# A decoder of two layers: small powers moved from VectorE to GpSimd, and the attention's exponentials split by bank with the products with V one step later

### Which function is being tuned?

```
def _layernorm(x, axis=-1, eps=1e-05):
    m = jnp.mean(x, axis=axis, keepdims=True)
    v = jnp.var(x, axis=axis, keepdims=True)
    return (x - m) / jnp.sqrt(v + eps)

x = _layernorm(x + _L0_attn_ref(...))    # stage 0: 16 heads of 16, RMS norm, rope, causal
x = _layernorm(x + _L0_xattn_ref(...))   # stage 1: two smooth-quantised int8 products
x = _layernorm(x + _L0_ffn_ref(...))     # stage 2: ternary weights, gelu
x = _layernorm(x + _L1_attn_ref(...))    # stage 3: 16 heads, latent K and V, window of 64 and 4 sinks
x = _layernorm(x + _L1_xattn_ref(...))   # stage 4: mixing with a softmax over the context
x = _layernorm(x + _L1_ffn_ref(...))     # stage 5: top 2 of 8 experts
```

```
s = jnp.sqrt(jnp.maximum(amax_x, EPS) / jnp.maximum(amax_w, EPS))
s = jnp.maximum(s, EPS)
xs = x / s
ws = w * s
```

### What does the change do?

**Powers.** GpSimd gets a table of exponents, -0.5 and 0.5. For each pair of batches VectorE raises `variances` after its statistics; GpSimd adds eps and raises to the power -0.5 in two instructions; `norm_apply` on VectorE waits for `rstd_ready`. `norm_factor` is gone. In `smooth_scales` VectorE raises `ratio_ready`, GpSimd raises to the power 0.5 and takes the maximum, and VectorE waits for `root_ready`. The calls of `inverse_deviations` and `smooth_roots` are put between GpSimd's other work.

**Attention.** The three banks have an exponential each, of 128 x 512, with a signal each way. The scores of pass n+1 for a bank wait only for that bank's exponential of pass n. The products with V of pass n-1 now follow the scores of pass n instead of going ahead of them. On ScalarE the copy of the outputs of pass n-1 stands between the second and the third exponential of pass n.

```diff
             alone(pool.memset(unround[:, :], -MAGIC), ones_set)
+            alone(pool.memset(exponents[:, 0, :], -0.5))
+            alone(pool.memset(exponents[:, 1, :], 0.5))
...
+            def inverse_deviations(stage, b):
+
+                n = normed(stage, b) // 2 + 1
+                pool.wait_ge(variances, n)
+                alone(pool.tensor_scalar(va[:, :], mv[:, :, 1], LN_EPS, None, ALU.add))
+                alone(pool.tensor_tensor(rstd[:, :], va[:, :], exponents[:, 0, 0:4], ALU.pow), rstd_ready)
+
+            def smooth_roots(linear, n):
+
+                pool.wait_ge(ratio_ready, linear)
+                alone(pool.tensor_tensor(qs[:, 2, 0:n], qs[:, 0, 0:n], exponents[:, 1, 0:n], ALU.pow))
+                alone(pool.tensor_scalar(qs[:, 1, 0:n], qs[:, 2, 0:n], Q_EPS, None, ALU.max), root_ready)
+
...
+            inverse_deviations(0, 0)
+            inverse_deviations(0, 2)
+            smooth_roots(1, B * DC)
             for b in range(B):
...
                 alone(pool.tensor_tensor(aa[:, b], sg[:, b % 2], hh[:, b % 2, :, D // 2:D], ALU.mult), Q["aa"])
+            smooth_roots(2, B)
+            inverse_deviations(1, 0)
+            inverse_deviations(1, 2)
             residual_bias(2, b2)
+            inverse_deviations(2, 0)
+            inverse_deviations(2, 2)
 
             pool.wait_ge(x_normed, 12)
             alone(pool.memset(Kh[MROW:MROW + 3, :, :, :].rearrange("p a b c -> p (a b c)"), -1.0), krow_set)
 
+            inverse_deviations(3, 0)
+            inverse_deviations(4, 0)
+            inverse_deviations(3, 2)
...
+            inverse_deviations(4, 2)
+            inverse_deviations(5, 0)
+            inverse_deviations(5, 2)
...
+            def exponentials(L, n, j):
+
+                a = A[L]
+                act.wait_ge(a["sT"], 3 * n + j + 1)
+                if n >= 2 and j == 0:
+
+                    act.wait_ge(a["av"], n - 1)
+                nc.scalar.activation(PT[:, n % 2, 512 * j:512 * (j + 1)], bank(3 + j), ACT.Exp, scale=NEG_SCALE)\
+                    .then_inc(a["pT"], 1)
...
                         n = (step - LAG) * NG + g
-                        if n >= 1:
-                            copy_outputs(L, n - 1)
                         if n >= 0:
-
-                            act.wait_ge(a["sT"], n + 1)
-                            if n >= 2:
-
-                                act.wait_ge(a["av"], n - 1)
-                            nc.scalar.activation(PT[:, n % 2, :], PS[:, 3:6, :].rearrange("p a b -> p (a b)"),
-                                                 ACT.Exp, scale=NEG_SCALE).then_inc(a["pT"], 1)
+                            exponentials(L, n, 0)
+                            exponentials(L, n, 1)
+                            if n >= 1:
+                                copy_outputs(L, n - 1)
+                            exponentials(L, n, 2)
...
-                link(ins)
-
-            def norm_factor():
-                link(v.tensor_scalar(va[:, :], mv[:, :, 1], LN_EPS, None, ALU.add))
-                rsqrt(rstd[:, :], va[:, :], nt[:, :])
+                ins.then_inc(variances, 1)
 
             def norm_apply(stage, b):
                 r = sums_of(stage, b)
+                dve.wait_ge(rstd_ready, normed(stage, b) // 2 + 1)
...
-                link(v.tensor_tensor(qs[:, 0, 0:n], amx[:, 0, 0:n], qs[:, 0, 0:n], ALU.mult))
-                rsqrt(qs[:, 1, 0:n], qs[:, 0, 0:n], qs[:, 2, 0:n])
-                link(v.tensor_tensor(qs[:, 1, 0:n], qs[:, 1, 0:n], qs[:, 0, 0:n], ALU.mult))
-                link(v.tensor_scalar(qs[:, 1, 0:n], qs[:, 1, 0:n], Q_EPS, None, ALU.max))
+                v.tensor_tensor(qs[:, 0, 0:n], amx[:, 0, 0:n], qs[:, 0, 0:n], ALU.mult).then_inc(ratio_ready, 1)
+                dve.wait_ge(root_ready, linear)
                 link(v.reciprocal(qs[:, 0, 0:n], qs[:, 1, 0:n]))
...
                 def exp_scores(b, g, n):
                     R = STK + 3
-                    if n >= 1:
-                        pe.wait_ge(a["pT"], n)
-                    else:
+                    if n == 0:
 
                         pe.wait_ge(a["mx"], 2 * (LAG * NG - 1))
                     for j in range(2):
                         bk = 3 + j
+                        if n >= 1:
+                            pe.wait_ge(a["pT"], 3 * (n - 1) + j + 1)
...
+                        last.then_inc(a["sT"], 1)
+                    if n >= 1:
+                        pe.wait_ge(a["pT"], 3 * n)
                     mask(bank(5), slice(5 * P, 6 * P), HG, True)
...
-                    pe.wait_ge(a["pT"], j + 1)
+                    pe.wait_ge(a["pT"], 3 * (j + 1))
...
+                        if n >= 0:
+                            if g == 0:
+
+                                pe.wait_ge(a["mrow"], 48 * (step - LAG + 1))
+                            exp_scores(step - LAG, g, n)
                         if n >= 1:
                             values(n - 1)
-                        if n >= 0:
-                            if g == 0:
-
-                                pe.wait_ge(a["mrow"], 48 * (step - LAG + 1))
-                            exp_scores(step - LAG, g, n)
```

More of the change, by code:

```diff
@@ L265, in post_ln_decoder_two_layers @@
         x_normed = sem("x_normed")
+        variances = sem("variances_of_a_pair")
+        rstd_ready = sem("rstd_ready")
+        ratio_ready = sem("ratio_ready")
+        root_ready = sem("root_ready")
         out_read = sem("out_read")
@@ L1044, in norm_pair @@
                 norm_stats(stage, b)
-                norm_factor()
                 norm_apply(stage, b)
@@ L1266, in attn_back @@
                                     .then_inc(a["mst"], 1)
+                        if L == 0 and step == B + 1 and g == 0:
+                            dve.wait_ge(tern_ready, 2)
                         if L == 0:
@@ L1279, in attn_back @@
                             norm_stats(3 * L, 0)
-                        elif g == 3 and step == LAG + 2:
-                            norm_factor()
                         elif g == 0 and step == LAG + 3:
@@ L1330, in _ @@
             link(channel_maxima(3))
[L1331 removed]
+            smooth_scales(1, B * DC)
             for b in range(B):
@@ L1419, in _ @@
                     norm_stats(1, 2)
-                elif n == 2:
-                    norm_factor()
                 elif n == 3:
@@ L1427, in _ @@
                     norm_stats(2, 0)
-                elif n == FCH + 3:
-                    norm_factor()
                 elif n == FCH + 4:
@@ L1530, in _ @@
                     norm_stats(4, 2)
-                elif n == 3:
-                    norm_factor()
                 elif n == 4:
@@ L1544, in _ @@
                     norm_stats(5, 0)
-                elif n == EC + 3:
-                    norm_factor()
                 elif n == EC + 4:
@@ L1756, in exp_scores @@
                             h = HG * g + 2 * j + i
-                            mm(bank(bk, S, i * S), K_[0:R, b, kv(h), 0:P], Qh[0:R, b, h, :],
-                               start=(causal and i == 0), stop=(not causal and i == 1))
+                            last = mm(bank(bk, S, i * S), K_[0:R, b, kv(h), 0:P], Qh[0:R, b, h, :],
+                                      start=(causal and i == 0), stop=(not causal and i == 1))
                         if causal:
-                            mm(two_heads(bk)[:, :, 0:P], ident16[:, :],
-                               mk[:, 3 * P:4 * P].unsqueeze(1).to_broadcast([P, 2, P]), start=False, stop=True)
+                            last = mm(two_heads(bk)[:, :, 0:P], ident16[:, :],
+                                      mk[:, 3 * P:4 * P].unsqueeze(1).to_broadcast([P, 2, P]), start=False, stop=True)
+                        last.then_inc(a["sT"], 1)
+                    if n >= 1:
+                        pe.wait_ge(a["pT"], 3 * n)
                     mask(bank(5), slice(5 * P, 6 * P), HG, True)
```

10 lines of the change are left out of this document (5 added, 5 removed).

### What does the profiler show before the change?

The page is one execution under the profiler, slowest core; times in us unless marked ns, Lnnn a source line. Parts: engine busy times, 40 slices in busy tenths (PEclk is TensorE's granted clock), DMA queues, the critical chain, the costliest instruction groups (busy, mean ns, idle before and its releaser), DMA issues.

```text
span 526.8 us, 8201 instructions
## 1 busy us (share of the span) xinstructions
PE 413.1 (78%) x3138; PEld 317.7 (60%) x3138; DVE 380.8 (72%) x972; ACT 236.1 (45%) x356; POOL 55.7 (11%) x39
## 2 busy tenths in 40 slices
PE   2905378999885665499998688989888889999993
PEld 2505355666654543278756565556666778988882
DVE  0489688667879989766758878645875987677646
ACT  1559523544443473266557713434443424432230
POOL 4400400004000020202064000000000600000000
PEclk9967599999997675579999989989998899999997
DMA  6800020000000000000000005970000000000101
GB/s 200 283 1 2 0 67 5 3 2 3 1 1 1 1 1 0 1 1 1 0 2 1 1 1 78 115 145 4 1 0 1 2 0 1 0 2 1 40 1 40
DMA packets 13126, 13.33 MB, mean 25 GB/s; under 512 B 2904, under 2 KB 12448, under 8 KB 12832
## 3 DMA queue, kind: packets, MB, share of 16 engines
q1 hardware_dynamic: 12224, 12.54, 10.9%
q10 hardware_dynamic: 864, 0.27, 0.3%
HBM read 11.56 MB, written 1.05 MB: 24 GB/s over the span
## 4 chain that ended last, share of the span: by engine, by line
PE 51%; DVE 33%; ACT 10%; issue 4%; DMA 1%; SPq 0%; POOL 0%; DVEq 0%; POOLq 0%; ACTq 0%
PE PS L2087 10%; PE PS L2104 6%; ACT arena L690 5%; PE PS L1705 4%; PE PS L1786 3%; DVE mx L1195 3%; PE PS L1683 3%; DVE mx L1190 3%; PE PS L1757 3%; PE PS L1827 2%; ACT PT L815 2%; DVE x L1037 2%; DVE stat L1017 2%; PE PS L1586 2%; DMA arena<-in_L_attn_Wv 1%
## 5 line engine op out<-in xcount | busy, mean ns | idle before, releaser
L2087 PE MATMUL PS<-arena_r 128*128 128x512 f32 x264 | 64.5, 393 | 1.5 <-ACT xT L690 1.5
L815 ACT ACTIVATE PT<-PS 128x1536 f32<-128x1536 f32 x32 | 46.4, 1451 | 41.4 <-PE PS L1765 41.4
L690 ACT ACTIVATE arena<-PS 96x1024 bf16<-96x1024 bf16 (+4 forms) x59 | 44.5, 807 | 31.7 <-PE PS L1683 16.8
L1683 PE MATMUL PS<-ident,arena 128*96 128x128 bf16 x416 | 32.0, 246 | 32.9 <-DVE arena L1074 30.9
L2087 PEld LDWEIGHTS PS<-arena_r 128*128 128x128 f32 x264 | 48.1, 188 | 11.3 <-issue 2.1
L1705 PE MATMUL PS<-masks,ident 128*128 128x512 bf16 x128 | 49.8, 389 | 5.1 <-DVE mx L1195 2.8
L1683 PEld LDWEIGHTS PS<-ident,arena 128*96 128x96 bf16 x416 | 29.8, 144 | 37.1 <-DVE arena L1074 32.5
L1190 DVE TENSOR_REDUCE mx<-PS 128x4 f32<-128x512 f32 x32 | 22.0, 687 | 26.9 <-PE PS L1724 26.9
L1195 DVE TENSOR_REDUCE mx<-PS 128x4 f32<-128x1024 f32 x32 | 39.0, 1218 | 0.5 <-PE PS L1737 0.5
L2104 PEld LDWEIGHTS PS<-arena_r 128*128 128x128 f32 x264 | 34.4, 191 | 2.5 <-DVE arena_r L1504 0.9
L2104 PE MATMUL PS<-arena_r 128*128 128x256 f32 x264 | 35.1, 283 | 0.7 <-DVE arena_r L1504 0.7
(11 more groups left out here) (225 smaller groups left out, 892.4 us busy)
## 6 DMA issues: line engine op xcount, KB each, us to landing
arena<-in_L_ffn_w SPq DMA_DIRECT2D x16, 176.0 KB, 10.4
arena<-in_L_ffn_w SPq DMA_DIRECT2D x2, 1024.0 KB, 11.4
arena<-in_L_ffn_w SPq DMA_DIRECT2D x2, 704.0 KB, 8.2
arena<-in_fside_BxS2xS SPq DMA_DIRECT2D x1, 1024.0 KB, 12.3
out<-x SPq DMA_DIRECT2D x4, 256.0 KB, 2.2
x<-in_x SPq DMA_DIRECT2D x1, 768.0 KB, 8.8
arena<-in_L_attn_Wq SPq DMA_DIRECT2D x2, 256.0 KB, 4.3
arena<-in_L_attn_Wo SPq DMA_DIRECT2D x2, 256.0 KB, 6.0
```

The lines of the kernel that those rows point to most:

```text
L690: return nc.scalar.activation(dst, src, ACT.Copy)
L815: nc.scalar.activation(PT[:, n % 2, :], PS[:, 3:6, :].rearrange("p a b -> p (a b)"), ACT.Exp, scale=NEG_SCALE).then_inc(a["pT"], 1)
L1683: last = nc.tensor.transpose(bank16(4 + n % 4, P, i * P, STK), s_, ident16[:, :])
L2087: last = mm(bank(2 * (n % 2) + gu), wp[c][:, gu, c_ * P:(c_ + 1) * P], xp[5][:, c, blk * 512:(blk + 1) * 512], start=(step == 0 and c == 0 ...
```

### How fast was the old version?

| | value |
|---|---|
| median of three runs | 526.07 us |
| the profiled execution | 529.01 us |
| its span, first to last instruction | 526.8 us |
| mean granted TensorE clock | 0.904 |
| PE busy | 413.1 us, 78% |
| VectorE busy | 380.8 us, 72% |
| ScalarE busy | 236.1 us, 45% |
| GpSimd busy | 55.7 us, 11% |
| chain that ended last | PE 51%, DVE 33%, ACT 10%, issue 4% |

### Faster or slower?

The kernel now needs 2.4% less time.

| | before | after |
|---|---|---|
| median | 526.08 us (523.81 to 528.26, 4 runs) | 512.56 us (511.72 to 514.0, 4 runs) |
| profiled execution, its span | 529.01, 526.8 us | 511.82, 510.0 us |
| granted TensorE clock | 0.904 | 0.912 |

The ratio of the times is 0.976, 95% interval 0.973 to 0.980: faster by 2.4%. Forecast were 513.9 us and a range of 507 to 521. Timed again beside the experiments, the changed kernel took 512.65 us (6 runs), ratio 0.976 (0.972 to 0.979).

The account below looks back on a forecast made before the run. No engine was full; the chain changes between PE, VectorE and ScalarE. Attention 5.6, exposed norms 2.6, channel scales 3.0 and (4,0) and (3,2) 1.0 made 12.2 us off the median 526.07: 513.9 us, range 507 to 521.

Parts of the forecast that it names:

- attention, layer 0: Layer 0 attention: 3.5 us of waits ahead of V and 0.7 of copies go, 0.7 of new waits come.
- attention, layer 1: Layer 1 attention: 2.8 us of waits ahead of V go, 0.7 us of new waits come.
- the stall without releaser: PE's wait in layer 1 attention that the profile puts down to nothing, 2.5 us; not counted in the sum.
- the two channel scales: Both calls of the channel scales, 2.62 us each on VectorE, gain in full: 2 x 1.5 = -3.0 us.
- (1,0) and (5,2): The norm PE waits for and the norm ending the kernel gain in full: 2 x (2.38 - 1.1) = -2.6 us.
- (4,0) and (3,2): Two successive norms before the router would gain 2.6 us, but the router needs the logits: -1.0 us.
- (2,2) and feed-forward: Norm (2,2), which PE passes without a wait, and norms in the feed-forward loop: nothing gained.
- The power: Power on GpSimd: 0.5 us, path 1.1 us; a rival had it slow, sum zero at about 2.8 us, chance 0.08.
- The relief of VectorE: Layer 0 attention: PE waits 1.4 us for VectorE's weight copies; half, 0.7 us, was taken as gained.
- The new wait for `OS`: Transposes wait for the copied outputs: 0.1 us in passes 1 to 7 of each layer, 1.4 us in all.
- More than forecast: Rival: layer 1's 2.5 us without a releaser lie beside loads and can go: 511.4 us, chance 0.09.
- The port: Rival: GpSimd's b2 additions block VectorE in the feed-forward loop, four times 0.73 us; experts' start gains nothing: 517.8 us, chance 0.12.

Follow-up runs that it names:

- again: The kernel before, unchanged, run for a second profile: 524.01 us (one run).
- E8: The changed kernel with GpSimd's b2 additions for batches 0 and 1 put back ahead of the power of norm (1,2): 514.20 us, ratio 0.980.
- E5: The changed kernel with every power on GpSimd executed twice: 520.77 us, ratio 0.990 to the kernel before.
- E1: The powers alone: the changed kernel with the attention as before: 515.84 us, ratio 0.985 to the kernel before.
- E2: The attention alone: the changed kernel with norm factors and roots on VectorE again: 520.59 us, ratio 0.991 to the kernel before.
- E3: E2 with the products with V before the new scores and the copy of outputs before the exponentials: 522.59 us, ratio 0.998.
- E4: The kernel before with V behind the scores and the copy behind the one long exponential: 528.04 us, ratio 1.007.
- E11: The changed kernel with SyncE's two 704 KB loads issued later: 513.37 us, ratio 0.976 to the kernel before.
- E10: The kernel before with SyncE's two 704 KB loads issued later: 526.62 us (one run).

### Why the prediction came out

The time, 512.56 for 513.9 us, hides errors of both signs, and its closeness is in part luck: of the 11.8 us found below against a forecast of 12.2, 1.3 are a stall that the sum had at nothing. Below, each term is set against the table, after against "again", the profile of before with the smaller stall.

| term of the sum | forecast | measured | by |
|---|---|---|---|
| attention, layer 0 | -3.5 | -4.4 | 83.8 to 79.4 |
| attention, layer 1 | -2.1 | -1.5 | 84.3 to 81.4, less the 1.34 us stall |
| the stall without releaser | 0 (a rival) | -1.3 | "again" |
| the two channel scales | -3.0 | -1.6 | 2.62 to 2.15, 2.62 to 1.53 |
| (1,0) and (5,2) | -2.6 | -1.7 | 2.38 to 1.53, twice |
| application of (1,0) | 0 | -0.4 | E8 |
| (4,0) and (3,2) | -1.0 | -0.1 to -0.3 in these profiles, more in others | L1599 to L2063, see below |
| (2,2) and feed-forward | 0 | -0.7 | table |

The measured terms make 11.8 us; the two profiled executions differ by 524.01 - 511.82 = 12.2 us. Two rows are less sure than they look: of the 0.7 us in the last, 0.3 are the feed-forward loop, within its spread, and layer 1 after the change has a spread of 1.6 us.

**The power was mis-sized,** and this is the term that was furthest off: 0.5 us forecast, 1.03 us measured, the path 1.1 against 1.53 us. The extrapolation from two additions, at 256 and 512 columns, gave the cost of the elements of an addition and nothing of the function: a power costs (1.64 - 1.03) / 4 = 0.15 us per column, where an addition costs 2.3 ns. The first scales, with eight columns, gained 0.5 us and not 1.5. Forecast were 5.6 us for scales and exposed norms, measured 3.3. E5 shows the place of each: twice the power returns 1.71 us at the first scales and 2.17 from the second to the norm. The bound of 1.32 us that I kept for the range held the four-column power, not the eight-column one.

**The relief of VectorE was under-counted.** I took half of the 1.4 us for which PE waited for copies. E1 shows the whole gone, and E2 shows that without the relief the wait would have grown to 2.6 us: a wait that the old order had partly hidden behind the waits ahead of V. Of the 1.4 us 1.2 went where 0.7 were forecast; against E2 it is 2.4.

**The attention was right in its mechanism.** The waits ahead of V went as forecast in both layers, 3.5 and 2.8 us. The pass in which maxima are taken is 3.50 us, forecast 3.4 to 3.5. The new wait for `OS` is there in its size: V begins at 93.55 and the transposes at 94.91, 1.36 us later, where I had them due after 1.24 and ready after 1.29 and a signal; 0.12 us a pass. No view lists so short a wait; it comes out of these starts.

**(4,0) and (3,2).** The applications take 1.38 us and are over before L702 begins at 395.39, and the router begins with the logits, as said. It even begins 1.0 us sooner, counted from the first product of stage 4: 22.5 us after it in "again", 21.5 in the changed kernel. But its own steps then lie beside GpSimd's subtractions, which the sum did not look at. VectorE in "again", VectorE after and GpSimd after:

```profile
414.36 0.18 DVE L1460 TENSOR_REDUCE g<-PS 128x4 f32<-128x32 f32 x1
415.50 0.21 DVE L1465 TENSOR_TENSOR gp<-gp,g 128x32 f32<-128x32 f32 x1
```
```profile
402.52 0.19 DVE L1490 TENSOR_REDUCE g<-PS 128x4 f32<-128x32 f32 x1 [6.90 <-PE PS L2084]
403.67 1.26 DVE L1495 TENSOR_TENSOR gp<-gp,g 128x32 f32<-128x32 f32 x1
398.17 7.53 POOL L707 TENSOR_TENSOR arena_r<-PT,arena_r 128x512 fp32r<-128x512 f32 x6
```

One step takes 1.26 us instead of 0.21, the router's weights are ready 6.8 us after its start instead of 5.7, and PE waits 0.3 us for them: the stretch is 28.2 to 28.3 us after and 28.4 to 28.6 before. So the microsecond was there and was lost again one step further on. It is not lost everywhere. Where the granted clock was 1.00 in the first 20 us of the stretch, the logits end sooner, 20.0 us after its start instead of 21.4, and there is more to gain: E3 and E4, with Newton steps, have 29.5 and 29.2 us, E8 and E11, with powers, 27.2 and 27.7. E2 and E10 have 29.6 us. In these profiles PE waits 2.9 us for the transposed x of (3,2) with Newton steps and 0.9 us with powers.

**(2,2),** which the sum had at nothing, gave 0.37 us in every profile with the powers taken once. Before the change:

```profile
266.81 1.38 DVE L1037 TENSOR_SCALAR x<-res,mv,rstd 128x256 f32<-128x256 f32 x4
269.34 1.10 PE L1632 MATMUL PS<-wqT,xT 128*128 128x256 f32 x4
```

PE did enter the transposes at 268.12 without a wait, but the application ran from 266.81 to 268.19, into them: from 268.12 to the next product (L1632) PE took 1.22 us, and 0.93 us (260.79 to 261.72) in the changed kernel, where x is complete 0.8 us before PE comes to it. A start without a wait did not show that the norm was covered.

**The rivals.** The power at 1.03 us is far from the 2.8 us at which the sum is zero. "More than forecast" was right in that the 2.5 us could go, but the reason given for it, loads that shift, is not what the runs show.

**The port.** The stretching is real, but not at the price of the rival: it had four times 0.73 us in the feed-forward loop, which is as long as before, and what shows is 1.1 us in the router instead. In E2 the Newton steps of (3,2) fall beside GpSimd's subtractions:

```profile
402.40 0.16 DVE L1021 SCALAR_TENSOR_TENSOR rstd<-nt,rstd 128x4 f32<-128x4 f32 x1
402.60 1.25 DVE L1019 TENSOR_TENSOR nt<-rstd 128x4 f32<-128x4 f32 x1
403.88 0.16 DVE L1020 SCALAR_TENSOR_TENSOR nt<-nt,va 128x4 f32<-128x4 f32 x1
404.08 1.14 DVE L1021 SCALAR_TENSOR_TENSOR rstd<-nt,rstd 128x4 f32<-128x4 f32 x1
405.25 2.81 DVE L1063 TENSOR_SCALAR x<-res,mv,rstd 128x256 f32<-128x256 f32 x2
```
```profile
402.56 2.64 POOL L691 TENSOR_TENSOR arena_r<-xT,arena_r 128x512 fp32r<-128x512 f32 x2 [124.15 <-ACT xT L710]
405.28 2.63 POOL L696 TENSOR_TENSOR arena_r<-PT,arena_r 128x512 fp32r<-128x512 f32 x2
```

A step on four columns takes 1.25 us instead of 0.16, as long as one of GpSimd's instructions. The Trainium skill, "SBUF — State Buffer", section "Who interferes with whom", says that a VectorE instruction with two SBUF inputs contends with a GpSimd instruction that reads SBUF, and that the shared port pair is an exclusive lock; these rows agree. By moving the factor off VectorE the change took its short steps out of this, and moved the router's into it.

### What carries over to other kernels?

A chain of short dependent steps costs its engine more than its own path: look for what else waits for that engine, here the copies of weights. A product moved later pays only if what follows it on the next engine is cut small enough to let its result through; price the pair, not each half. And an unknown function's cost per element can't be had from an addition's: keep a bound that grows with the elements. Last, a wait that a change shortens is worth only what the next step leaves of it: look at what will run beside that step once it comes sooner, as the router's steps did here beside GpSimd's subtractions.

### What did the runs show of the hardware?

- A power on GpSimd took 0.71 to 0.73 us for 128 x 2, 1.03 for 128 x 4 and 1.64 for 128 x 8; the addition of a constant on 128 x 4 0.23 us. The first power in the program is no longer than the others:

```profile
127.07 0.23 POOL L663 TENSOR_SCALAR va<-mv 128x4 f32<-128x4 f32 x1 [2.44 <-DVE mv L1067]
127.38 1.04 POOL L664 TENSOR_TENSOR rstd<-va,exponents 128x4 f32<-128x4 f32 x1
```

  The 6 us for freshly loaded code of the Trainium skill's "GPSIMD Engine Reference", section "2.1 Instruction dispatch", don't appear; the code of this function may have been there already, which no run shows.
- VectorE's instructions with two inputs in SBUF, 0.16 to 0.21 us by themselves on 4 and 32 columns, took 1.1 to 1.3 us beside GpSimd's two-input subtractions; four applications took 3.26 to 5.54 us instead of 1.38.
- A short handover from VectorE to GpSimd took 0.16 us (205.92 + 0.38 to 206.46) and back 0.05 us (206.76 + 1.02 to 207.83).
- PE stood still for 0.9 to 2.5 us without a releaser at the same matmul of the order, in all four profiles of kernels with the norms on VectorE and V ahead of the new scores, and in none of the other nine for over 0.4 us. In one of them the granted clock fell behind it.
